# Message-passing GNN on one core: edge inputs and node ranges loaded for eight steps at a time in place of four

**Trace summary.** The page is one execution under the profiler, slowest core; times in us unless marked ns, Lnnn a source line. Parts: engine busy times, 40 slices in busy tenths (PEclk is TensorE's granted clock), DMA queues, the critical chain, the costliest instruction groups (busy, mean ns, idle before and its releaser), DMA issues.

```text
span 6405.7 us, 30905 instructions
## 1 busy us (share of the span) xinstructions
PE 2887.6 (45%) x6948; PEld 1570.8 (25%) x6948; DVE 3520.3 (55%) x4568; ACT 341.4 (5%) x526; POOL 4766.5 (74%) x5016
## 2 busy tenths in 40 slices
PE   4444444444444444444444444444444444444444
PEld 3222222222222222222222222222222222222222
DVE  4555555555555455555555555545555555555555
ACT  1000000000000000000000000000000000000001
POOL 6777777777777677777777777767777777777776
PEclk6656656666566556655566565656555656556665
DMA  4222222222222122222222222212222222222221
GB/s 123 47 48 47 48 47 48 47 47 47 47 47 47 39 46 46 46 46 46 46 46 46 46 46 46 46 43 45 46 45 45 44 45 45 46 46 46 46 46 35
DMA packets 315269, 304.82 MB, mean 48 GB/s; under 512 B 111625, under 2 KB 199356, under 8 KB 314714
## 3 DMA queue, kind: packets, MB, share of 16 engines
q0 software_dynamic: 160224, 164.84, 14.3%
q1 hardware_dynamic: 97424, 106.51, 5.9%
q10 hardware_dynamic: 57426, 31.41, 1.8%
HBM read 279.40 MB, written 22.83 MB: 47 GB/s over the span
## 4 chain that ended last, share of the span: by engine, by line
POOL 73%; issue 24%; PE 1%; DMA 1%; DVE 1%; ACT 0%; SPq 0%; DVEq 0%; ACTq 0%
POOL p_src L646 73%; DMA q_tab<-p_src 1%; PE bank L817 0%; PE bank L818 0%; DVE work_ps L1291 0%; ACT p_src L879 0%; DMA p_src<-p_tab,idx_all 0%; PE bank L825 0%; DVE folds L1307 0%; PE bank L797 0%; PE bank L677 0%; PE work_ps L784 0%; DVE p_src L1288 0%; DMA state<-state 0%; DMA q_tab<-stage 0%
## 5 line engine op out<-in xcount | busy, mean ns | idle before, releaser
L646 POOL DMA_INDIRECT p_src<-p_tab,idx_all x4983 | 4740.8, 951 | 1606.8 <-issue 1517.0
L1288 DVE TENSOR_TENSOR p_src<-work_ps,p_src 128x512 f32<-128x512 f32 x624 | 431.1, 691 | 2692.2 <-DMA p_src<-p_tab,idx_all 2681.6
L797 PE MATMUL bank<-hot,folds 128*128 128x96 f32 x2496 | 661.4, 414 | 1977.6 <-DVE folds L1307 1977.6
L784 PE MATMUL work_ps<-w_edges,msg 128*128 128x512 f32 x1248 | 1123.6, 1000 | 29.8 <-DMA windows_sb<-q_tab 29.8
L797 PEld LDWEIGHTS bank<-hot,folds 128*128 128x128 f32 x2496 | 531.5, 295 | 2246.9 <-DVE folds L1307 2192.6
L1302 DVE SCALAR_TENSOR_TENSOR work_ps<-work_ps,rel 128x1024 f32<-128x1024 f32 x624 | 768.5, 1232 | 21.5
L1291 DVE TENSOR_TENSOR work_ps<-p_src,bank 128x1024 f32<-128x1024 f32 x624 | 766.7, 1229 | 21.2
L1307 DVE TENSOR_REDUCE folds<-work_ps 128x256 f32<-128x1024 f32 x624 | 757.6, 1214 | 0.1
L817 PE MATMUL bank<-state,gate_w 128*128 128x468 f32 x324 | 269.5, 931 | 492.2 <-ACT chunk_sum L958 337.1
L794 PE MATMUL bank<-hot,counts 128*34 128x96 bf16 x416 | 67.8, 257 | 919.5 <-DVE folds L1307 914.1
L785 PE MATMUL bank<-pick 97*128 97x256 f32 x624 | 321.0, 617 | 0.0
(11 more groups left out here) (150 smaller groups left out, 1399.9 us busy)
## 6 DMA issues: line engine op xcount, KB each, us to landing
p_src<-p_tab,idx_all POOLq DMA_INDIRECT x4983
msg<-in_edge_k SPq DMA_DIRECT2D x156, 256.0 KB
pick<-rel_tab SPq DMA_DIRECT2D x312, 96.0 KB
windows_sb<-q_tab ACTq DMA_DIRECT2D x312, 24.0 KB
windows_sb<-q_tab SPq DMA_DIRECT2D x312, 24.0 KB
pick<-q_tab ACTq DMA_DIRECT2D x312, 24.0 KB
pick<-q_tab SPq DMA_DIRECT2D x312, 24.0 KB
p_tab<-stage ACTq DMA_DIRECT2D x52, 117.0 KB
```

The costliest lines, as they stand in the source:

```text
L646: pool.indirect_dma_start(out=p_src[r][0:rows, t, :], out_offset=None, in_=p_tab[l][0:NODES, :], in_offset=bass.IndirectOffsetOnAxis(ap=id ...
L784: nc.tensor.matmul(edge_ps[k % 2], attrs[n % 2][:, s, :], w1_edges[:, l, :], start=True, stop=True)
L797: last = nc.tensor.matmul(fold_ps, folds[:, b, :], hot_all[n % 2][:, s * BLOCKS + b, 1:WINDOW + 1], start=(b == 0), stop=(b == BLOCKS - 1))
L1288: nc.vector.tensor_tensor(rows, edge_ps[k % 2], rows, ALU.add).then_inc(with_edge, 1)
```

**Timings so far.**

| | value |
|---|---|
| time, median of 3 runs | 6410.98 us (6410.18 to 6412.11) |
| profiled execution | 6407.47 us, span 6405.7 us |
| POOL busy | 4766.5 us (74%) |
| DVE busy | 3520.3 us (55%) |
| PE busy | 2887.6 us (45%) |
| ACT busy | 341.4 us (5%) |
| chain that ended last | POOL 73%, issue 24%, PE 1%, DMA 1%, DVE 1% |
| DMA | 304.82 MB, mean 48 GB/s |

**Reference program.**

```python
h = x @ enc_W + enc_b
for l in range(3):
    cat = concatenate([h[src], h[dst], edge_attr], -1)
    m = relu(cat @ msg_W1[l] + msg_b1[l]) @ msg_W2[l] + msg_b2[l]
    agg = segment_sum(m, dst, num_segments=n_nodes)
    h = gru_cell(agg, h, ...)            # per layer
y = relu(h @ ro_W1 + ro_b1) @ ro_W2 + ro_b2
out = layernorm(x + y)
```

**Modification.** Attributes, one-hot rows and windows are now loaded for batches of eight steps. The attribute buffers move from `msg` into the row buffers 4 to 7 of `p_src`, which the encoder also uses for staging, so that in layer 0 their loads come after `all_stored`. The one-hot rows fill the whole of `pick`. There are 16 window slots in five homes (`windows_sb`, `pre`, `p_src` 2 and 3, and both `msg`); all five are zeroed at the start, after `rel_stored`, because `pre` is read by that store. One DMA brings the attributes of eight steps, two DMAs the one-hot rows; windows still take one DMA a step from each of the two engines. The first mix of a batch waits for everything of the batch.

```diff
+BATCH = 2 * GROUP
+BATCHES = STEPS // BATCH
+LOADS = 16 * (1 + BATCH)
@@
-        attrs = [msg[s][:]...[:, 0:GROUP * 128]... for s in range(2)]
+        attrs = [p_src_all[:, 4 + 2 * s:6 + 2 * s].rearrange("p s g f -> p (s g f)").rearrange("p (s e) -> p s e", e=128) for s in range(2)]
+        window_homes = [windows_sb[:].rearrange("p s f -> p (s f)"), both, p_src_all[:, 2:4].rearrange("p s g f -> p (s g f)")] + [
+            msg[s][:].rearrange("p g f -> p (g f)")[:, 0:2 * BLOCKS * PAIR] for s in range(2)]
@@ SyncE
+            def batch_inputs(o, i):
+                if o >= 2:
+                    sp.wait_ge(mixed, BATCH * (o - 1))
+                sp.dma_start(attrs[o % 2].rearrange("q (g s) p -> q g (s p)", g=2), io["edge_k"][2 * i:2 * i + 2].rearrange("g q e -> q g e")).then_inc(edges_in[o % 2], 16)
+                wide = BATCH * 128
+                for b in range(BLOCKS):
+                    sp.dma_start(hot_rows[o % 2][REACH * b:REACH * (b + 1), :],
+                                 rel_tab[b:b + 1, wide * i:wide * (i + 1)].to_broadcast([REACH, wide])).then_inc(rows_in[o % 2], 16)
+            def batch_windows(l, o, i):
+                for g in (2 * i, 2 * i + 1):
+                    bases = group_bases(sp, mybir.EngineType.SP, g)
+                    for j in range(GROUP):
+                        here = q_tab[l][bass.ds(bases[j], REACH), :]
+                        pairs = bass.AP(here.tensor, here.offset, [[HID, REACH], [1, PAIR]])
+                        sp.dma_start(windows_of[BATCH * (o % 2) + GROUP * (g % 2) + j][0:REACH, 0:PAIR], pairs).then_inc(edges_in[o % 2], 16)
@@ SyncE, each layer
-                    for g in range(2):
-                        group_inputs(n0 + g, g)
+                    if l == 0:
+                        all_stored(sp, l)
+                    for i in range(2):
+                        batch_inputs(o0 + i, i)
...
-                    all_stored(sp, l)
-                    for g in range(2):
-                        group_windows(l, n0 + g, g)
+                    if l:
+                        all_stored(sp, l)
+                    for i in range(2):
+                        batch_windows(l, o0 + i, i)
@@ TensorE, mix
                 if s == 0:
-                    pe.wait_ge(edges_in[n % 2], LOADS * (n // 2 + 1))
-                    pe.wait_ge(ahead_in[n % 2], 16 * GROUP * (n // 2 + 1))
+                    pe.wait_ge(edges_in[o % 2], LOADS * (o // 2 + 1))
+                    pe.wait_ge(ahead_in[o % 2], 16 * BATCH * (o // 2 + 1))
+                if s % GROUP == 0:
                     pe.wait_ge(hot_t_made, n + 1)
@@ ScalarE, each layer
-                    for at, n in ((windows_sb[:]..., 2 * GROUP), (spare[0], GROUP), (spare[1], GROUP)):
+                    for home, n in zip(window_homes, (4, 4, 4, 2, 2)):
@@
-                        if m % GROUP == 0 and GROUP <= m < STEPS - GROUP:
-                            g = m // GROUP + 1
-                            act.wait_ge(mixed, GROUP * (GROUPS * l + g - 1))
-                            windows_ahead(l, GROUPS * l + g, g)
+                        if m % BATCH == 0 and BATCH <= m < STEPS - BATCH:
+                            i = m // BATCH + 1
+                            act.wait_ge(mixed, BATCH * (BATCHES * l + i - 1))
+                            windows_ahead(l, BATCHES * l + i, i)
@@ VectorE, start
-                nc.vector.memset(windows_sb[:], 0.0)
-                for s in range(2):
-                    last = nc.vector.memset(spare[s], 0.0)
+                dve.wait_ge(rel_stored, 16 * BLOCKS)
+                for home in window_homes:
+                    last = nc.vector.memset(home, 0.0)
                 last.then_inc(windows_clear, 1)
```

More of the change, by code:

```diff
@@ L28 @@
 HOT = WINDOW + 2
-LOADS = 16 * (1 + GROUP)
+BATCH = 2 * GROUP
+BATCHES = STEPS // BATCH
+LOADS = 16 * (1 + BATCH)
 REACH = 48
@@ L149, in build @@
         pick = [sb(f"pick{s}", [128, STEP]) for s in range(2)]
-        hot_rows = [pick[s][:, 0:GROUP * 128] for s in range(2)]
+        hot_rows = [pick[s][:] for s in range(2)]
         windows_sb = sb("windows_sb", [128, GROUP, BLOCKS * PAIR])
-        spare = [pick[s][:, GROUP * 128:STEP] for s in range(2)]
-        windows_of = [windows_sb[:, s, :] for s in range(GROUP)] + [
-            spare[s // 2][:, s % 2 * BLOCKS * PAIR:(s % 2 + 1) * BLOCKS * PAIR] for s in range(GROUP)]
         hot_t_all = windows_sb[:].rearrange("p s f -> p (s f)").bitcast(BF16)
@@ L163, in build @@
         msg = [sb(f"msg{s}", [128, EDGE_TILES, HID + 1]) for s in range(2)]
-        attrs = [msg[s][:].rearrange("p g f -> p (g f)")[:, 0:GROUP * 128].rearrange("p (s e) -> p s e", e=128) for s in range(2)]
+        attrs = [p_src_all[:, 4 + 2 * s:6 + 2 * s].rearrange("p s g f -> p (s g f)").rearrange("p (s e) -> p s e", e=128) for s in range(2)]
+        window_homes = [windows_sb[:].rearrange("p s f -> p (s f)"), both, p_src_all[:, 2:4].rearrange("p s g f -> p (s g f)")] + [
+            msg[s][:].rearrange("p g f -> p (g f)")[:, 0:2 * BLOCKS * PAIR] for s in range(2)]
+        windows_of = [home[:, at * BLOCKS * PAIR:(at + 1) * BLOCKS * PAIR] for home, n in zip(window_homes, (4, 4, 4, 2, 2)) for at in range(n)]
         run_counts = sb("run_counts", [128, GROUP * BLOCKS * 2])
@@ L503, in _ @@
             sp.wait_ge(rel_stored, 16 * BLOCKS)
[L505 to L510, removed]
-                for b in range(BLOCKS):
[L512 to L521, removed]
+            def batch_inputs(o, i):
[3 more added lines that the diff above has]
+                wide = BATCH * 128
+                for b in range(BLOCKS):
+                    sp.dma_start(hot_rows[o % 2][REACH * b:REACH * (b + 1), :],
[7 more added lines that the diff above has]
+                        sp.dma_start(windows_of[BATCH * (o % 2) + GROUP * (g % 2) + j][0:REACH, 0:PAIR], pairs).then_inc(edges_in[o % 2], 16)
             def shift_counts(c):
@@ L545, in _ @@
                 for l in range(LAYERS):
-                    n0 = GROUPS * l
-                    for g in range(2):
-                        group_inputs(n0 + g, g)
+                    o0 = BATCHES * l
+                    if l == 0:
+                        all_stored(sp, l)
+                    for i in range(2):
+                        batch_inputs(o0 + i, i)
                     if l == 1:
                         shift_counts(LOOPED)
-                    all_stored(sp, l)
-                    for g in range(2):
-                        group_windows(l, n0 + g, g)
+                    if l:
+                        all_stored(sp, l)
+                    for i in range(2):
+                        batch_windows(l, o0 + i, i)
                         if l == 0:
[L555 to L563, removed]
+                            chunk_nodes(i)
+                    if l == LAYERS - 1:
+                        fast_rows(0)
+                    if l == 0:
+                        shift_counts(0)
+                        chunk_nodes(2)
+                    for i in range(2, BATCHES):
+                        batch_inputs(o0 + i, i)
+                        batch_windows(l, o0 + i, i)
+                        if l == LAYERS - 1:
+                            fast_rows(i - 1)
+                        if l == 0:
+                            shift_counts(i - 1)
+                            chunk_nodes(i + 1)
                     if l == 0:
@@ L775, in mix @@
             def mix(k):
-                l, m, n, s = k // STEPS, k % STEPS, k // GROUP, k % GROUP
+                l, m, n, o, s = k // STEPS, k % STEPS, k // GROUP, k // BATCH, k % BATCH
                 if s == 0:
-                    pe.wait_ge(edges_in[n % 2], LOADS * (n // 2 + 1))
-                    pe.wait_ge(ahead_in[n % 2], 16 * GROUP * (n // 2 + 1))
+                    pe.wait_ge(edges_in[o % 2], LOADS * (o // 2 + 1))
+                    pe.wait_ge(ahead_in[o % 2], 16 * BATCH * (o // 2 + 1))
+                if s % GROUP == 0:
                     pe.wait_ge(hot_t_made, n + 1)
                 if m == 0:
[L783 to L786, removed]
+                    pe.wait_ge(bias_rows, 16 * len(window_homes) * (l + 1))
+                nc.tensor.matmul(edge_ps[k % 2], attrs[o % 2][:, s, :], w1_edges[:, l, :], start=True, stop=True)
+                nc.tensor.matmul(node_ps[k % 2], hot_rows[o % 2][0:ROWS + 1, s * 128:(s + 1) * 128],
+                                 windows_of[k % (2 * BATCH)][0:ROWS + 1, :], start=True, stop=True).then_inc(mixed, 1)
             def spread_step(k):
@@ L986, in fast_chunk, with windows_ahead @@
                         act.dma_start(chunk_rows(io["out"][0:(CHUNKS - 1) * CHUNK, :], c), y_out[:]).then_inc(out_done, 16)
[L988 to L994, removed]
+            def windows_ahead(l, o, i):
+                for g in (2 * i, 2 * i + 1):
+                    bases = group_bases(act, mybir.EngineType.Activation, g)
+                    for j in range(GROUP):
```

(24 more changed lines are left out.)

**Predicted.** GpSimd's 4,983 gathers at 1.256 us each, some 6,259 of 6,406 us, were taken to set the end. Layer 0's start adds +1.8, +2.4 and +1 to +3 us, about +6, giving 6417 us, range 6411 to 6430.

**Outcome.** Run time stayed within half a per cent, up by 0.15%.

The changed kernel takes 6419.21 us (median of 40 runs, 6416.27 to 6422.04) against 6410.48 us (40 runs, 6406.66 to 6412.73): 8.7 us more, ratio 1.0015 with a 95% interval of 1.0010 to 1.0019. The profiled executions differ by as much: spans of 6414.5 and 6405.7 us. The direction and the range held, and the outcome is the one called likeliest (within 0.2%); the sum of the prediction (+6 us) was short of the +8.7 us.

The account below looks back on a forecast made before the run.

Parts of the forecast that it names:

- the one called likeliest: Whole kernel: time within 0.2% of the kernel before, chance 0.77, against faster 0.03 and slower 0.20.
- the sum of the prediction: Start of layer 0: zeroing, eight windows, and doubled loads with bias rows together make the end about 6 us later.
- Nothing to gain within a layer: Within a layer: no gather is touched, fewer or lumpier waits and load issues fall in slack, removing nothing from the path.
- More zeroing ahead of the loads: Start of layer 0: zeroing grows from 2,048 to 4,096 columns, at 0.91 us for 1,024, +1.8 us.
- Eight windows in place of four: Layer 0's first mix: 1.89 us to issue four more, plus about half a microsecond reading their bases, +2.4 us.
- Double bytes about the windows: Start of layer 0: twice the attributes and one-hot rows queued ahead, five ScalarE bias rows for three, +1 to +3 us.
- Layers 1 and 2 at no cost: Their starts: first join waited for its gather, needed only after sixteen gathers, 20 us; four more windows fit, +0.
- The rival: Load bursts delay gathers: 0.42 us for each of 78 batches, 33 us, 6450 us in all; chance of slower 0.20.

**Why the prediction was right, and where it was short.**

The main cause of the loss (8.7 us of 6410) is the start of layer 0: GpSimd, whose gathers set the end, stood 9.65 us at the third step in place of 3.92, and that step began 7.22 us later, because the first mix (TensorE's first use of the loads, which the first join waits for) came 7.25 us later. With the start's three causes mended and all else of the change kept, the third step began 6.14 us earlier than in the changed kernel and the time was 2.7 us over the kernel before; with the load bursts also cut to their old size the time was that of the kernel before (ratio 1.0000, 0.9991 to 1.0009).

- Nothing to gain within a layer: right. The gathers kept their 951 ns and their 1.256 us pace; loads issued less often saved time only on engines that wait for GpSimd anyway.
- More zeroing ahead of the loads, predicted +1.8 us: measured +2.15 between the first zeroing and the first load, the rest being gaps between five operations in place of three. With half of the zeroing moved into a stretch in which VectorE waits for the encoder the first mix came 2.67 us earlier, 0.96 of it chance of that execution's start, and the time was 7.1 us over in place of 8.7.
- Eight windows in place of four, predicted +2.4 us: SyncE's last needed window was issued 2.50 us later after the first load, so this term was right. ScalarE's came another 0.53 us behind it, because ScalarE issues five bias rows first, and so the last window to be waited for is ScalarE's where it was SyncE's. With the first mix waiting for four windows only, the stall shrank by 2.4 us.
- Double bytes about the windows, predicted +1 to +3 us together with the bias rows: the first mix started 4.51 us after the issue of the last window in place of 3.03, +1.48, and with the 0.53 of the bias rows +2.01, the middle of the range. The prediction thought of bytes ahead in the queues only. With the second batch's inputs moved behind the first windows the mix came later still, at 91.20 us, because the burst then left beside ScalarE's last needed windows, and the mix started 6.24 us after their issue. The place of the burst in time counts, not only its place in SyncE's queue. The Trainium skill says in "DMA: Bandwidth & Descriptors", section "Queues, rings and completion order", that each DMA engine takes turns between the queues it has work for, a packet at a time. The trace agrees in kind, since the windows on ScalarE's queue were used 6.24 us after issue instead of 4.51 when the burst on SyncE's queue left beside them; the turns themselves no run here shows.
- Layers 1 and 2 at no cost: right. The first mix came 7.91 us after the layer's first gather in place of 4.59, but the join came 11.33 us after it in both kernels, held by its gather.
- The rival, that larger bursts make gathers late at 0.42 us for each of 78 batches, 33 us in all: its kind is real, its size is not. In the changed kernel's profile two gathers were late, by 0.56 us together, both in layer 0; in the kernel with the three mended causes three, by 2.2 us; and none once the bursts were halved.

So the path was right and so was each of its terms; that the middle of the +1 to +3 was met is luck, for no row of before prices it. The terms of the start came to +6 and measured +6.7 (2.15 + 3.03 + 1.48); a later start of the zeroing (0.59 us, not shown to be the change's doing) brings the profile to 7.25. Where the sum was short is what it had put at nothing: the late gathers (0.56 us in this profile, 1.4 to 2.6 us in the four edited kernels with the same bursts), 0.3 us at the first layer boundary and 0.7 us behind the last gather. The boundary differs by 0.6 us between two profiles of the kernel before, so its 0.3 may be chance. The stretch behind the last gather was 32.29 us in both of those and 32.4 to 33.1 in the six profiles of the changed kernel and its edits; what makes it longer isn't settled.

**What to carry to other kernels.**

Where one engine runs at a fixed pace and everything else hides behind it, batching the hidden loads has nothing to gain and can lose where nothing hides them yet: price the first use after the start first, and the steady state behind it (here 7.2 us at the start, and 0.6 to 2.6 us in late gathers). The first consumer should wait only for what it uses itself, and a large prefetch should leave behind every small load that the first use waits for, on whichever queue that is issued: here it did no harm when it left 0.8 us after the last of them, and cost 1.6 us when it left beside them. Mending one of several causes of one stall may bring little, or even lose, until the others are mended with it.

**What the runs showed of the hardware.**

- The matrix product that waited for small loads of 24 KB started 2.4 us after the issue of the last of them on ScalarE's queue with 0.9 MB issued on SyncE's queue before it, 4.5 us with 1.8 MB, and 6.2 us when 0.9 MB went before and 0.9 MB more left in the same two microseconds. In the kernel before, where the last small load was on SyncE's own queue behind some 0.9 MB, it was 3.0 us.
- A gather of GpSimd that began at 75.76, just as the loads of the start did, took 1.92 us in place of 0.95; in two of the edited kernels the same gather again began with the loads and took 1.93 and 1.92. With the start of the loads elsewhere it took 0.95 (at 74.84 in the kernel with less zeroing, whose loads began at 72.59).
- Gathers number 148, 724, 1108 and 1300 of layer 0 were late by 0.1 to 1.1 us, one or more of them in each of the five kernels with bursts of 0.9 MB, and none in the three profiles with bursts of half that. The numbers differ by multiples of 192. All but one of the 14 start 1.4 to 1.7 us after the last large packet of the burst. Why these gathers, and why only in layer 0, is open.
